# A reordered eight-core transformer kernel: more warm-up products in the head, a second expert layer in quarter arrays, an ordered copy of x's signs

## The chip, the cores and the metric

The kernel runs on the 8 cores of one Trainium2 chip. Each core takes 4 of the 32 sequences and computes them from input to output; the cores don't talk to each other, and each has its own copy of the weights. The metric is the device time in microseconds (us) of the slowest core. In the text TensorE is PE in the profile, VectorE is DVE, ScalarE is ACT, GpSimd is POOL and SyncE is SP, which here only issues DMAs.

## The reference

A sequence x is 512 rows of 128 channels. Five stages follow each other:

1. Binarised convolution: `sign(x)` (+1 where x >= 0, else -1) with `sign(kernel)`, 3 taps, 128 to 64 channels, no padding: 510 rows. Then bias and batch normalisation.
2. `h = h + attention(layernorm(h))`: 8 heads; scores are `q k^T / sqrt(64)` with q, k of 32 channels, softmax over the 510 keys, and context times a 64 x 64 matrix a head.
3. `h = h + mixture(layernorm(h))`: a hidden layer of 256 with exact gelu, a gate over 8 experts, and the chosen expert's 256 x 64 product times its probability.
4. `h = h + linear_attention(layernorm(h))`: causal relu of `q k^T`, divided by the row's number, times v.
5. `h = h + experts(layernorm(h))`: a router picks 2 of 6 experts; each expert has three layers of 64 x 64:

```python
h1 = relu(einsum('bsd,edh->bseh', features, expert_w1) + expert_b1)
h2 = relu(einsum('bseh,ehf->bsef', h1, expert_w2) + expert_b2)
expert_out = einsum('bsef,efo->bseo', h2, expert_w3) + expert_b3
```

The two chosen experts' outputs are added with softmax weights.

## The kernel before

**Tables set the order.** Each engine has a table of steps, written out by hand: `PE_STEPS` (line 88), `DVE_STEPS` (120), `ACT_STEPS` (141), `POOL_STEPS` (162), `SP_STEPS` (170). `scores@0.4` means: step `scores`, sequence b = 0, number k = 4. `steps_of` (178) reads a table, and each engine runs its own list strictly in that order, one function a step; a step first waits on semaphores for what it needs. A step that waits holds up all behind it on its engine. `bank` (536) hands the three PSUM banks `g_bank` round in the order of `PE_STEPS`, and `bank_free` (1311) makes TensorE wait until the step three places back has been read out.

**The head.** At its start TensorE waits for data. `keep_warm` (1324), the step `warm@0.n`, fills that time: n products of the identity matrix with itself, into a bank that nobody reads. They need only the identity, which POOL makes first. DVE's `heads_first` (957) takes the first row off the attention weights as soon as they are loaded, in two halves; `fold_heads` (1332) multiplies Q and K of 4 heads a half. DVE's `signs@0` (1079) turns x of sequence 0 into signs, and `xq@0` (`turn_x`, 1375) transposes them on TensorE. ScalarE's `x_columns` (785) copies the result from PSUM to `xq_t`, and undoes there the order in which x's rows were loaded (row 4q + n lies at partition q, block n): it writes with a stride of 4 elements. `conv@0` (1403) multiplies by the signs of the convolution's kernel (`kernel_signs`, 953). DVE then has the batch normalisation (`batch_norm`, 1083), the layer norm (`moments1`, `centre1`, `parts1`, with `root1` on POOL between), the scales of the heads (`heads_peak`, `heads_tops`, `heads_split`; TensorE's `turn_head_peaks` and `spread_heads` between them), and `z` (`project_head`, 1414) gives the projected heads. The signs of the sequences 1 to 3 are POOL's (708). DVE's `weight_peaks` (988) reduces the other weights; `turn_weight_peaks` and `spread_weights` on TensorE carry the result round.

**The attention.** For a pair of heads p and a block of 128 rows, `max@b.m` (1430) makes the scores with one pass for the row maxima, which DVE's `maxima` (1098) takes, 64 a core; there is one pair of banks for them, so the next `max` waits for the last maximum. Four of these give a pair's `shift`, which goes over TensorE, ScalarE and a DMA of SP (575) into `z_all`. `scores@b.m` (1449) then makes the shifted scores in three passes, on two 64-row halves of the array into `s_bank0` and `s_bank1`; ScalarE's `exp` takes two steps a block; `ctx@b.q` (1464) multiplies the result with the rows, on two column halves of the array into one bank.

**The last stages** of a sequence (`vo`, `hid`, `gate`, `y`, `zl`, `vl`, `lg`, `av`, `rh`, `rl`, `e1`, `e2`, `o`) are mixed into the attention of the next ones; those of b = 2 and b = 3 stand alone at the end. The six experts are three pairs. `e1` (`first_layer`, 1580) makes 128 rows, two experts' 64, a pair. `e2` (`second_layer`, 1585) multiplies by a 128 x 128 matrix in f32 whose two diagonal blocks are the two experts' weights and whose other blocks are zeros; ScalarE's `layer2` (904) adds the bias `eb2` and applies relu. `o` (`third_layer`, 1590) does the third layer for all three pairs, with `e3` built the same way. All these weights lie in one tile, `wide`, loaded as one DMA from `wide_pack`.

**Loads.** SP issues, in this order: x of b = 0, the convolution's weights, x of b = 1, five loads of weights (`wide` the last and largest), then x of b = 2 and b = 3. ScalarE's queue issues the batch normalisation's rows and the attention weights `attn_in`.

Of the kernel before, what the change touches and what calls it, by code (L numbers as in the profile page):

```python
# [93 lines left out]
max@0.13 ctx@0.6 z@1.0 scores@0.8 max@0.14 ctx@0.7 max@0.15 scores@0.9 ctx@0.8 max@1.0 shift@0.3 scores@0.10 ctx@0.9
max@1.1 z@1.1 scores@0.11 max@1.2 ctx@0.10 scores@0.12 max@1.3 z@1.2 ctx@0.11 max@1.4 scores@0.13 shift@1.0 ctx@0.12
max@1.5 scores@0.14 ctx@0.13 max@1.6 scores@0.15 ctx@0.14 max@1.7 scores@1.0 z@1.3 ctx@0.15 scores@1.1 shift@1.1
max@1.8 ctx@1.0 scores@1.2 max@1.9 sums@0 vo@0.0 scores@1.3 max@1.10 vo@0.1 vo@0.2 max@1.11 scores@1.4 vo@0.3
ctx@1.1 scores@1.5 max@1.12 shift@1.2 ctx@1.2 scores@1.6 ctx@1.3 conv@2 scores@1.7 xq@3 ctx@1.4 max@1.13 scores@1.8
xt2@0 ctx@1.5 scores@1.9 max@1.14 hid@0 ctx@1.6 ctx@1.7 xt1@2 max@1.15 scores@1.10 ctx@1.8 z@2.0 gate@0 y@0.0
max@2.0 shift@1.3 y@0.1 max@2.1 scores@1.11 ctx@1.9 max@2.2 ctx@1.10 ctx@1.11 max@2.3 scores@1.12 z@2.1 y@0.2  # L100
shift@2.0 scores@1.13 max@2.4 y@0.3 max@2.5 scores@1.14 z@2.2 ctx@1.12 max@2.6 scores@1.15 ctx@1.13 ctx@1.14
scores@2.0 max@2.7 ctx@1.15 z@2.3 max@2.8 scores@2.1 ctx@2.0 max@2.9 sums@1 scores@2.2 vo@1.0 shift@2.1 vo@1.1
max@2.10 scores@2.3 vo@1.2 vo@1.3 max@2.11 scores@2.4 ctx@2.1 xt3@0 max@2.12 scores@2.5 ctx@2.2 ctx@2.3 max@2.13
scores@2.6 shift@2.2 conv@3 ctx@2.4 max@2.14 scores@2.7 zl@0 ctx@2.5 scores@2.8 vl@0 ctx@2.6 scores@2.9 max@2.15
xt1@3 ctx@2.7 lg@0.0 z@3.0 lg@0.1 scores@2.10 max@3.0 shift@2.3 z@3.1 ctx@2.8 max@3.1 scores@2.11 xt2@1 lg@0.2
lg@0.3 max@3.2 ctx@2.9 scores@2.12 max@3.3 hid@1 ctx@2.10 ctx@2.11 max@3.4 scores@2.13 shift@3.0 z@3.2 av@0 max@3.5
scores@2.14 gate@1 y@1.0 scores@2.15 max@3.6 ctx@2.12 ctx@2.13 max@3.7 scores@3.0 ctx@2.14 ctx@2.15 scores@3.1
max@3.8 y@1.1 shift@3.1 y@1.2 y@1.3 scores@3.2 max@3.9 ctx@3.0 ctx@3.1 max@3.10 scores@3.3 sums@2 z@3.3 vo@2.0
max@3.11 scores@3.4 xt4@0 vo@2.1 vo@2.2 rh@0 scores@3.5 max@3.12 ctx@3.2 ctx@3.3 scores@3.6 max@3.13 shift@3.2
vo@2.3 xt3@1 scores@3.7 max@3.14 ctx@3.4 ctx@3.5 scores@3.8 rl@0 zl@1 vl@1 max@3.15 scores@3.9 ctx@3.6 ctx@3.7  # L110
scores@3.10 lg@1.0 shift@3.3 lg@1.1 ctx@3.8 scores@3.11 ctx@3.9 ctx@3.10 scores@3.12 lg@1.2 xt2@2 lg@1.3 ctx@3.11
scores@3.13 hid@2 ctx@3.12 ctx@3.13 scores@3.14 av@1 e1@0.0 gate@2 scores@3.15 y@2.0 ctx@3.14 ctx@3.15 y@2.1 y@2.2
sums@3 vo@3.0 vo@3.1 y@2.3 vo@3.2 e2@0.0 e1@0.1 vo@3.3 e2@0.1 e1@0.2 xt4@1 warm@0.18 rh@1 e1@1.0 e2@0.2 rl@1 o@0.0
# [13 lines left out]
parts1@2 max@1.14 hid@0 max@1.15 gate@0 shift@1.3 max@2.0 gate_end@0 max@2.1 max@2.2 y@0.0 y@0.1 max@2.3 shift@2.0
y@0.2 max@2.4 max@2.5 y@0.3 max@2.6 moments3@0 max@2.7 centre3@0 max@2.8 parts3@0 shift@2.1 sums@1 max@2.9 vo@1.0
max@2.10 vo@1.1 max@2.11 vo@1.2 vo@1.3 shift@2.2 max@2.12 max@2.13 moments2@1 centre2@1 conv@3 moments1@3 max@2.14
centre1@3 parts1@3 zl@0 max@2.15 parts2@1 lg@0.0 shift@2.3 max@3.0 lg@0.1 max@3.1 lg@0.2 max@3.2 lg@0.3 max@3.3  # L130
shift@3.0 max@3.4 hid@1 av@0 gate@1 max@3.5 max@3.6 max@3.7 shift@3.1 moments4@0 gate_end@1 centre4@0 y@1.0 y@1.1
# [1552 lines left out]
```

## Time and profile before

| | us |
|---|---|
| median of the runs shown | 294.06 (291.78, 294.06, 295.91) |
| the profiled execution | 296.56 |
| span of its slowest core (core 7), first to last instruction | 294.8 |
| spans of the other cores | 288.9 to 292.8 |
| TensorE busy on core 7 | 278.4 (94%) |
| DVE busy on core 7 | 220.4 (75%) |

The profile is of one execution on all 8 cores. The views name a core where it isn't the slowest. A timeline row has its start in us from the span's start, the time until its last instruction ends, the engine, the line of the kernel, the operation, what it writes and reads, its shape, and how many instructions (x22) it joins. Behind the arrow in brackets stands how long the engine was idle before it and what ended that. "PEclk" is the share of full clock that the chip granted TensorE in a stretch. Matmuls overlap in the pipeline, so the length of a row of many is less than their number times the length of one.

### The profile page before, as it was taken

How to read it: one execution, taken by the hardware profiler on the slowest of the kernel's cores; microseconds unless marked ns; L12 is line 12 of the kernel's file. 1: busy time of each engine (PE TensorE's matmuls, PEld its weight loads, DVE VectorE, ACT ScalarE, POOL GpSimd, SP SyncE). 2: the span in 40 equal slices, each digit the busy share in tenths (PEclk: the TensorE clock that was granted, in tenths of full speed). 3: DMA queues.
4: the chain of work that ended last, by engine and by line, in shares of the span. 5: the costliest groups of instructions: out<-in, count | busy, mean ns of one | idle time of the engine just before them, and what ended most of it. 6: DMA issues, size and time to landing. Idle time of an engine off the chain costs nothing.

```text
span 294.8 us, 5720 instructions; the slowest of 8 cores (288.9 to 294.8 us)
## 1 busy us (share of the span) xinstructions
PE 278.4 (94%) x2005; PEld 138.9 (47%) x2005; DVE 220.4 (75%) x567; ACT 164.6 (56%) x279; POOL 139.3 (47%) x269
## 2 busy tenths in 40 slices
...
DMA packets 4276, 4.04 MB, mean 14 GB/s; under 512 B 3128, under 2 KB 3448, under 8 KB 4120
## 3 DMA queue, kind: packets, MB, share of 16 engines
...
q10 hardware_dynamic: 128, 0.20, 0.3%
q14 instruction: 12, 0.10, 0.1%
...
## 4 chain that ended last, share of the span: by engine, by line
PE 69%; DVE 20%; POOL 3%; issue 3%; DMA 2%; ACT 1%; ACTq 0%; POOLq 0%; DVEq 0%
PE g_bank L1307 27%; PE c_bank L1476 18%; PE s_bank L1460 12%; PE m_bank L1307 6%; DVE neg_max L1101 5%; DMA attn_in<-attn_pack 2%; DVE ln_stats L1040 2%; PE s_bank L1329 1%; DVE ln_moments L1043 1%; PE s_bank L1307 1%; DVE o_tmp L1268 1%; POOL vo_tmp L726 1%; DVE att_t L1203 1%; DVE ln_d L1051 1%; PE g_bank L1394 1%
## 5 line engine op out<-in xcount | busy, mean ns | idle before, releaser
L837 ACT ACTIVATE probs<-s_bank,exp_scale 128x512 f32<-128x512 f32 x128 | 81.7, 683 | 52.5 <-PE s_bank L1460 52.0
L1101 DVE TENSOR_REDUCE neg_max<-m_bank 128x2 f32<-128x1020 f32 x64 | 78.0, 1218 | 27.3 <-PE m_bank L1307 26.9
L1476 PE MATMUL c_bank<-probs,xn 128*64 128x512 f32 (+1 forms) x256 | 66.9, 619 | 0.0
L1460 PE MATMUL s_bank<-z_all,xt 64*128 64x512 f16 x384 | 52.8, 381 | 0.3
L720 POOL TENSOR_TENSOR z_all<-z_whole,z_all 128x512 f16<-128x512 f32 x16 | 18.4, 1156 | 41.5 <-ACT z_whole L812 39.9
L704 POOL TENSOR_TENSOR ln_r<-ln_var,minus_half 128x4 f32<-128x4 f32 x16 | 17.4, 1087 | 37.5 <-DVE ln_var L1045 37.5
L1460 PEld LDWEIGHTS s_bank<-z_all,xt 64*128 64x128 f16 x384 | 15.8, 95 | 31.0 <-ACT probs L837 10.5
L1307 PE MATMUL m_bank<-xt,z_all 64*128 64x510 f16 x128 | 25.0, 386 | 2.8 <-DVE neg_max L1101 2.5
L1329 PE MATMUL s_bank<-idb 128*128 128x128 bf16 x300 | 24.3, 245 | 1.6 <-POOL idb L619 1.6
L1476 PEld LDWEIGHTS c_bank<-probs,xn 128*64 128x64 f32 (+1 forms) x256 | 14.0, 136 | 24.6 <-issue 20.6
L1329 PEld LDWEIGHTS s_bank<-idb 128*128 128x128 bf16 x300 | 22.1, 112 | 5.0 <-issue 1.9
L779 ACT ACTIVATE xt<-g_bank 128x512 f16<-128x512 f16 (+1 forms) x16 | 11.3, 703 | 20.5 <-PE g_bank L1399 15.7
L1307 PEld LDWEIGHTS m_bank<-xt,z_all 64*128 64x128 f16 x128 | 6.2, 93 | 30.0 <-DVE neg_max L1101 18.5
L726 POOL TENSOR_TENSOR y_tmp<-y_tmp 128x256 f32<-128x256 f32 x14 | 10.3, 735 | 20.4 <-DVE y_tmp L1182 20.3
L1307 PE MATMUL g_bank<-vo_blocks,context 128*128 128x128 f32 x128 | 16.8, 280 | 0.0
L1307 PEld LDWEIGHTS g_bank<-vo_blocks,context 128*128 128x128 f32 x128 | 15.6, 192 | 2.2 <-issue 1.7
L729 POOL TENSOR_TENSOR o_tmp<-o_tmp 128x192 f32<-128x192 f32 x14 | 8.9, 639 | 15.2 <-DVE o_tmp L1268 15.2
L909 ACT ACTIVATE e_t<-g_bank,wide 128x512 f32<-128x512 f32 x12 | 8.2, 686 | 12.0 <-PE g_bank L1307 11.8
L1307 PE MATMUL g_bank<-mix_hi,hid_lo 128*128 128x8 f16 (+1 forms) x64 | 14.9, 273 | 0.0
L1307 PE MATMUL g_bank<-mix_lo,hid_hi 128*128 128x8 f16 (+1 forms) x64 | 14.9, 273 | 0.0
L1307 PE MATMUL g_bank<-mix_hi,hid_hi 128*128 128x8 f16 (+1 forms) x64 | 14.9, 272 | 0.0
L1182 DVE TENSOR_TENSOR y_tmp<-g_bank,gate 128x512 f32<-128x512 f32 x16 | 10.9, 689 | 4.0 <-PE g_bank L1307 2.5
...
## 6 DMA issues: line engine op xcount, KB each, us to landing
...
z_all<-shift_rows SPq DMA_DIRECT2D x16, 2.0 KB
sum_rows<-context SPq DMA_DIRECT2D x16, 4.0 KB
...
```

Of the source, the lines that this page charges most:

```text
L704: g.tensor_tensor(ln[which - 1]["r"][:], ln[which - 1]["var"][:], minus_half[:], ALU.pow).then_inc(factor_ready[which].sem, 1)
L720: g.tensor_tensor(z_all[:, k, 1, :], z_whole[k % 2][:], z_all[:, k, 0, :], ALU.subtract).then_inc(heads_lo_in.sem, 1)
L726: chain.link(pool, g.tensor_tensor(t[:, 0:4], t[:, 0:4], t[:, 4:8], ALU.add))
L729: chain.link(pool, g.tensor_tensor(t[:, 0:3], t[:, 0:3], t[:, 3:6], ALU.add))
L779: a.activation(dst(b), bank(what, b)[:].bitcast(dt)[:, 0:width], ACT.Copy).then_inc(signal_.sem, 1)
L837: a.activation(probs[m % PROBS][:], s_bank[m % 2][:], ACT.Exp, scale=exp_scale[:, h:h + 1]).then_inc(probs_ready.sem, 1)
L1101: v.tensor_reduce(neg_max[:].rearrange("p (q s t) -> p q s t", q=PAIRS, s=2)[:, p, :, t], m_pair[:, :, 0:T], axis=AX, op=ALU.max, negate=T ...
L1182: v.tensor_tensor(y_tmp[k % 2][:], bank("y", b, k)[:].rearrange("p (e d) -> p e d", e=E0), over(gate[:, k, :, None], [P, E0, D]), ALU.mult ...
L1307: last = t_.matmul(dst, lhs, rhs, start=start and n == 0, stop=n == len(pairs) - 1, skip_group_check=True)
L1329: t_.matmul(s_bank[1][:, 0:P], idb[:], idb[:], start=True, stop=True, skip_group_check=True)
L1460: last = t_.matmul(s_bank[s][:], xt1[b % 2][half(s), x_part, columns(j)], z_all[half(s), p, z_part, :], start=n == 0, stop=n == 2, skip_gr ...
L1476: last = t_.matmul(c_bank[s * D:(s + 1) * D, :], xn1[b % 2][0:keys, j, :], probs[(2 * q + s) % PROBS][0:keys, :], start=j == 0, stop=j == ...
```

## The change

It has four parts.

- **Tables.** `PE_STEPS`, `DVE_STEPS`, `ACT_STEPS`, `POOL_STEPS` and `SP_STEPS` are written anew. In all there are 337 warm-up products instead of 300. In the head, 78, 8, 4, 6, 6, 10, 23, 17, 3, 37, 19, 4, 4, 3 and 6 stand where 56, 22, 15, 10, 10, 8, 18, 19, 11 and 18 stood. `fold_heads@0.0` now precedes `xq@0`; on DVE both halves of `heads_first`, and `kernel_signs`, precede `signs@0`. Later steps are shuffled by a place or a few.
- **Quarter arrays in `e2`.** Each pair's product becomes two of 64 rows by 64 columns, one expert each. For pair 1 (`CROSSED`) the two results change places: the expert of rows 0 to 63 comes out in partitions 64 to 127.
- **Two small tiles** hold pair 1's third-layer weights and second-layer bias with their halves exchanged. Four DMAs behind x on SP's queue load them, with a semaphore `crossed_in`, for which `layer2` (b = 0, pair 1) and `third_layer` (b = 0) wait once; both steps use the exchanged tiles for pair 1.
- **The copy of x's signs** runs over (q, n) instead of (n, q): it reads PSUM with a stride and writes `xq_t` in order.

The head of the tables and the code:

```diff
 PE_STEPS = """
-warm@0.56 xq@0 fold_heads@0.0 spread_bn@0 conv@0 fold_heads@0.1 xq@1 warm@0.22 conv@1 turn_head_peaks@0 warm@0.15
-xt1@0 spread_heads@0 warm@0.10 z@0.0 warm@0.10 max@0.0 turn_wo@0 z@0.1 warm@0.8 max@0.1 z@0.2 warm@0.18 max@0.2
-warm@0.19 max@0.3 fold_model@0 warm@0.11 max@0.4 shift@0.0 warm@0.18 max@0.5 z@0.3 scores@0.0 turn_weight_peaks@0
-max@0.6 scores@0.1 ctx@0.0 max@0.7 scores@0.2 ctx@0.1 max@0.8 shift@0.1 xq@2 scores@0.3 max@0.9 ctx@0.2 scores@0.4
+warm@0.78 warm@0.8 fold_heads@0.0 warm@0.4 xq@0 spread_bn@0 warm@0.6 conv@0 xq@1 warm@0.6 fold_heads@0.1 conv@1
+warm@0.10 turn_head_peaks@0 warm@0.23 spread_heads@0 xt1@0 warm@0.17 z@0.0 turn_wo@0 warm@0.3 max@0.0 warm@0.37
+max@0.1 warm@0.19 max@0.2 z@0.1 warm@0.4 max@0.3 z@0.2 warm@0.4 max@0.4 warm@0.3 shift@0.0 fold_model@0 z@0.3 xq@2
+max@0.5 warm@0.6 scores@0.0 max@0.6 scores@0.1 max@0.7 ctx@0.0 scores@0.2 ctx@0.1 max@0.8 shift@0.1 scores@0.3
+turn_weight_peaks@0 ctx@0.2 max@0.9 scores@0.4 ctx@0.3 max@0.10 scores@0.5 xt1@1 max@0.11 ctx@0.4 scores@0.6
...
-lg@3.0 lg@3.1 warm@0.3 xt4@2 lg@3.2 lg@3.3 rh@2 e1@2.0 o@1.3 rl@2 e1@2.1 av@3 e1@2.2 e2@2.0 e2@2.1 e2@2.2 warm@0.13
-o@2.0 warm@0.8 xt4@3 o@2.1 rh@3 o@2.2 e1@3.0 o@2.3 rl@3 e1@3.1 e2@3.0 e1@3.2 e2@3.1 e2@3.2 warm@0.13 o@3.0 o@3.1
+o@1.1 o@1.2 zl@3 warm@0.11 vl@3 warm@0.4 lg@3.0 lg@3.1 warm@0.3 xt4@2 lg@3.2 lg@3.3 rh@2 o@1.3 e1@2.0 rl@2 e1@2.1
+e1@2.2 av@3 e2@2.0 e2@2.1 e2@2.2 warm@0.16 o@2.0 warm@0.17 xt4@3 o@2.1 rh@3 o@2.2 e1@3.0 o@2.3 rl@3 e1@3.1 e2@3.0
+e1@3.2 e2@3.1 e2@3.2 warm@0.9 o@3.0 o@3.1 o@3.2 o@3.3
 """
 DVE_STEPS = """
-heads_first@0.0 signs@0 heads_first@0.1 kernel_signs@0 conv@0 moments1@0 centre1@0 heads_peak@0 parts1@0
-heads_tops@0 conv@1 heads_split@0.0 heads_split@0.1 max@0.0 moments1@1 max@0.1 max@0.2 wo_turned@0 max@0.3 shift@0.0
-max@0.4 weight_peaks@0 max@0.5 centre1@1 max@0.6 parts1@1 max@0.7 shift@0.1 max@0.8 weight_tops@0 max@0.9 max@0.10
+heads_first@0.0 heads_first@0.1 kernel_signs@0 signs@0 conv@0 moments1@0 centre1@0 heads_peak@0 parts1@0
+heads_tops@0 conv@1 heads_split@0.0 moments1@1 heads_split@0.1 max@0.0 max@0.1 max@0.2 max@0.3 wo_turned@0 shift@0.0
+max@0.4 max@0.5 centre1@1 max@0.6 weight_peaks@0 max@0.7 shift@0.1 max@0.8 parts1@1 max@0.9 weight_tops@0 max@0.10
...
 ACT_STEPS = """
-xq@0 bn_rows@0 xq@1 xt1@0 z@0.0 z@0.1 z@0.2 shift@0.0 exp@0.0 exp@0.1 z@0.3 exp@0.2 exp@0.3 exp@0.4 exp@0.5
+xq@0 bn_rows@0 xq@1 xt1@0 z@0.0 z@0.1 z@0.2 shift@0.0 z@0.3 exp@0.0 exp@0.1 xq@2 exp@0.2 exp@0.3 exp@0.4 exp@0.5
...
 POOL_STEPS = """
-signs@1 root1@0 z_low@0.0 consts@0 signs@2 root1@1 z_low@0.1 z_low@0.2 vo_first@0 split_rows@0 signs@3 z_low@0.3
+signs@1 root1@0 z_low@0.0 root1@1 signs@2 consts@0 z_low@0.1 vo_first@0 z_low@0.2 signs@3 z_low@0.3 z_low@1.0
...
+                for half in range(2):
+                    here, there = slice(half * D, (half + 1) * D), slice((1 - half) * D, (2 - half) * D)
+                    e3_lo, eb2_lo = PACK["e3"][0] + CROSSED * P, PACK["eb2"][0] + CROSSED
+                    sp.dma_start(e3_crossed[here, :], wide_pack[there, e3_lo:e3_lo + P]).then_inc(crossed_in, 16)
+                    sp.dma_start(eb2_crossed[here, :], wide_pack[there, eb2_lo:eb2_lo + 1]).then_inc(crossed_in, 16)
...
-                a.activation(xq_t[:, 0:T_IN].rearrange("c (q n) -> c n q", n=NB),
-                             bank("xq", b)[:].bitcast(BF16)[:, 0:T_IN].rearrange("c (n q) -> c n q", n=NB),
+                a.activation(xq_t[:, 0:T_IN].rearrange("c (q n) -> c q n", n=NB),
+                             bank("xq", b)[:].bitcast(BF16)[:, 0:T_IN].rearrange("c (n q) -> c q n", n=NB),
...
+                if b == 0 and k == CROSSED:
+                    act.wait_ge(crossed_in, 16 * 4)
                 a.activation(e2_t[:, k, :], bank("e2", b, k)[:], ACT.Relu,
-                             bias=eb2_c[:, k:k + 1]).then_inc(layer2_in.sem, 1)
+                             bias=eb2_crossed[:] if k == CROSSED else eb2_c[:, k:k + 1]).then_inc(layer2_in.sem, 1)
...
-                product(bank("e2", b, k)[:], [(e2_w[:, k, :], e1_t[:, k, :])]).then_inc(layer2_ready.sem, 1)
+                for s in range(2):
+                    rows_, cols_ = slice(s * D, (s + 1) * D), slice(s * D, (s + 1) * D)
+                    to = slice((1 - s) * D, (2 - s) * D) if k == CROSSED else cols_
+                    last = product(bank("e2", b, k)[to, :], [(e2_w[rows_, k, cols_], e1_t[rows_, k, :])])
+                last.then_inc(layer2_ready.sem, 1)
...
+                    if b == 0:
+                        pe.wait_ge(crossed_in, 16 * 4)
...
-                    last = product(G[:, columns(p)], [(e2_t[:, p, columns(k)], e3_w[:, p, :])], start=False)
+                    last = product(G[:, columns(p)], [(e2_t[:, p, columns(k)],
+                                                       e3_crossed[:] if p == CROSSED else e3_w[:, p, :])], start=False)
```

## Rows read from the trace of the kernel before

**Rows 1.** Spans and mean granted TensorE clock of three of the cores.

```profile
core 1: 288.9 us, clock 1.000
...
core 5: 292.8 us, clock 0.979
...
core 7: 294.8 us, clock 0.974
```

**Rows 2.** Windows of core 7, TensorE alone: window, its length, busy time (instructions), clock.

```profile
core 7: us, PE busy (x), PEclk, DMA share, GB/s
...
10.00:14.00 4.00, 4.00 (x27) 0.50 0.94 319
```

**Rows 3.** Timeline of core 7: the head up to `scores@0.4`.

```profile
1.62 5.57 PE L1329 MATMUL s_bank<-idb 128*128 128x128 bf16 x56 [1.62 <-POOL idb L619]
...
7.42 0.17 DVE L962 COPY q_first<-attn_in 32x24 f32<-32x24 f32 x1 [7.42 <-DMA attn_in<-attn_pack]
...
8.51 0.41 DVE L1081 TENSOR_SCALAR x_sign<-x_in 128x512 bf16<-128x512 f32 x1
...
9.06 0.38 PE L1383 MATMUL g_bank<-idb,x_sign 128*128 128x128 bf16 x4 [1.87 <-DVE x_sign L1081]
...
9.48 1.30 ACT L789 ACTIVATE xq_t<-g_bank 128x512 bf16<-128x512 bf16 x1 [5.98 <-PE g_bank L1383]
...
14.65 2.55 PE L1329 MATMUL s_bank<-idb 128*128 128x128 bf16 x22
...
45.14 0.82 PE L1460 MATMUL s_bank<-z_all,xt 64*128 64x512 f16 x6
```

**Rows 4.** Timeline of core 1: the same stretch.

```profile
1.62 5.27 PE L1329 MATMUL s_bank<-idb 128*128 128x128 bf16 x56 [1.62 <-POOL idb L619]
...
5.71 0.90 SPq L546 DMA_DIRECT2D x_in<-x  x2
5.77 0.94 DVE L963 TENSOR_TENSOR attn_in<-attn_in,q_first 32x768 f32<-32x768 f32 x1
...
7.20 0.38 PE L1383 MATMUL g_bank<-idb,x_sign 128*128 128x128 bf16 x4 [0.30 <-DVE x_sign L1081]
7.51 1.10 PE L1307 MATMUL s_bank<-attn_in 32*128 32x64 f32 x8
...
7.85 0.24 DVE L955 TENSOR_SCALAR k_sign<-conv_in_w 128x192 bf16<-128x192 f32 x1
...
10.86 1.39 PE L1329 MATMUL s_bank<-idb 128*128 128x128 bf16 x22
...
23.10 1.22 DVE L1101 TENSOR_REDUCE neg_max<-m_bank 128x2 f32<-128x1020 f32 x1 [0.49 <-PE m_bank L1307]
...
27.06 10.52 SPq L578 DMA_DIRECT2D z_all<-shift_rows  x2
...
39.22 0.82 PE L1460 MATMUL s_bank<-z_all,xt 64*128 64x512 f16 x6
```

**Rows 5.** Timeline of core 0, TensorE alone: its first 56 products.

```profile
1.62 6.01 PE L1329 MATMUL s_bank<-idb 128*128 128x128 bf16 x56 [1.62 <-POOL idb L619]
```

**Rows 6.** Timeline of core 7 near the end: a copy of ScalarE without stride.

```profile
265.26 0.60 ACT L779 ACTIVATE xt<-g_bank 128x512 f16<-128x512 f16 x1 [2.33 <-PE g_bank L1399]
```

**Rows 7.** Windows of core 7 from 38 to 230 us, TensorE alone: their sum.

```profile
sum 192.00, PE 190.61; mean PE 19.06
```

**Rows 8.** Chain of waits of core 1: start, us until the next, what.

```profile
61.43 0.32 PE m_bank L1307 x2
61.75 0.65 PE s_bank L1460 x6
...
69.63 1.01 PE c_bank L1476 x4
70.64 0.75 PE s_bank L1460 x6
```

**Rows 9.** Timeline of core 7, TensorE alone: a second layer of today.

```profile
281.93 1.02 PE L1307 MATMUL g_bank<-e_t,wide 128*128 128x512 f32 x2
```

More of the change, by code:

```diff
@@ L44 @@
 EP = E1 // 2
+CROSSED = 1
 SLOTS = H0 * NB
@@ L94 @@
[L94 to L113, printed above, removed]
@@ new lines @@
+scores@0.9 max@0.15 ctx@0.8 scores@0.10 shift@0.3 max@1.0 ctx@0.9 scores@0.11 max@1.1 z@1.2 ctx@0.10 max@1.2
+scores@0.12 ctx@0.11 max@1.3 scores@0.13 ctx@0.12 max@1.4 scores@0.14 ctx@0.13 shift@1.0 max@1.5 scores@0.15
+ctx@0.14 z@1.3 max@1.6 scores@1.0 ctx@0.15 max@1.7 scores@1.1 ctx@1.0 shift@1.1 max@1.8 scores@1.2 sums@0 vo@0.0
+max@1.9 scores@1.3 vo@0.1 vo@0.2 scores@1.4 ctx@1.1 vo@0.3 max@1.10 scores@1.5 ctx@1.2 max@1.11 scores@1.6 ctx@1.3
+shift@1.2 conv@2 scores@1.7 max@1.12 xq@3 ctx@1.4 scores@1.8 ctx@1.5 xt2@0 max@1.13 scores@1.9 hid@0 ctx@1.6
@@ new lines @@
+ctx@2.5 ctx@2.6 max@2.14 scores@2.8 xt1@3 ctx@2.7 scores@2.9 max@2.15 z@3.0 lg@0.0 lg@0.1 scores@2.10 max@3.0 xt2@1
+lg@0.2 shift@2.3 ctx@2.8 max@3.1 scores@2.11 z@3.1 lg@0.3 ctx@2.9 max@3.2 scores@2.12 hid@1 max@3.3 ctx@2.10
+ctx@2.11 scores@2.13 max@3.4 av@0 gate@1 shift@3.0 scores@2.14 max@3.5 y@1.0 z@3.2 scores@2.15 max@3.6 y@1.1
+scores@3.0 max@3.7 ctx@2.12 ctx@2.13 ctx@2.14 ctx@2.15 scores@3.1 max@3.8 y@1.2 scores@3.2 max@3.9 y@1.3 shift@3.1
+sums@2 max@3.10 scores@3.3 ctx@3.0 ctx@3.1 ctx@3.2 ctx@3.3 scores@3.4 max@3.11 vo@2.0 z@3.3 vo@2.1 scores@3.5
@@ new lines @@
+max@3.12 vo@2.2 shift@3.2 xt4@0 ctx@3.4 scores@3.6 max@3.13 rh@0 xt3@1 vo@2.3 max@3.14 scores@3.7 rl@0 zl@1 max@3.15
+scores@3.8 ctx@3.5 ctx@3.6 scores@3.9 ctx@3.7 vl@1 shift@3.3 scores@3.10 ctx@3.8 ctx@3.9 scores@3.11 ctx@3.10 lg@1.0
+lg@1.1 scores@3.12 ctx@3.11 xt2@2 lg@1.2 lg@1.3 scores@3.13 hid@2 ctx@3.12 ctx@3.13 scores@3.14 av@1 e1@0.0 gate@2
+scores@3.15 y@2.0 ctx@3.14 ctx@3.15 y@2.1 y@2.2 sums@3 vo@3.0 vo@3.1 y@2.3 vo@3.2 e2@0.0 e1@0.1 vo@3.3 e2@0.1 e1@0.2
+xt4@1 warm@0.10 rh@1 e2@0.2 e1@1.0 rl@1 o@0.0 xt2@3 o@0.1 hid@3 o@0.2 warm@0.16 o@0.3 e2@1.0 warm@0.15 gate@3 e1@1.1
@@ L127 @@
[L127 to L131, printed above, removed]
@@ new lines @@
+max@0.4 max@0.5 centre1@1 max@0.6 weight_peaks@0 max@0.7 shift@0.1 max@0.8 parts1@1 max@0.9 weight_tops@0 max@0.10
+max@0.11 shift@0.2 max@0.12 max@0.13 max@0.14 weight_scales@0 max@0.15 shift@0.3 max@1.0 max@1.1 max@1.2 max@1.3
+max@1.4 shift@1.0 max@1.5 max@1.6 max@1.7 shift@1.1 causal_scales@0 max@1.8 sums@0 vo@0.0 vo@0.1 vo@0.2 max@1.9
+vo@0.3 max@1.10 max@1.11 shift@1.2 moments2@0 centre2@0 conv@2 max@1.12 parts2@0 moments1@2 centre1@2 max@1.13
+parts1@2 max@1.14 hid@0 max@1.15 gate@0 shift@1.3 max@2.0 gate_end@0 max@2.1 y@0.0 y@0.1 max@2.2 max@2.3 shift@2.0
```

81 lines of the change are left out of this document (44 added, 37 removed).

## The prediction

> **What bounds the kernel now.** I read the spans of the cores first. The metric is the slowest core, and the cores don't agree: core 1 takes 288.9 us at a mean granted clock of 1.000, core 5 takes 292.8 at 0.979 and core 7 takes 294.8 at 0.974 [rows 1]. All do the same work, so the next question is where the late ones lose it. The windows of core 7 show a granted clock of 0.50 from 10 to 14 us [rows 2], the lower of the two levels (1.2 GHz of 2.4), and 22 warm-up products at 14.65 take 2.55 us there [rows 3] against 1.39 on core 1 [rows 4]. Before that clock fell, core 7's TensorE had run its 56 warm-up products to 7.2 us and then waited for the signs of x: DVE got the attention weights at 7.42, had the signs at 8.92, and TensorE turned them from 9.06 [rows 3]. Core 1 turned them at 7.20 [rows 4] and kept the full clock.
>
> The timeline then gives two marks. X is the start of `xq@0`: 7.20 on core 1, 9.06 on core 7. S is the start of `scores@0.4`: 39.22 and 45.14 [rows 3, 4]. From S to the end both cores take the same 249.7 us (288.9 - 39.22; 294.8 - 45.14). So core 7's 5.9 us are lost before S: 1.9 because X is late, 4.0 between X and S, at half clock for much of it. Between X and S the path is mostly DVE (a maximum is 1.22 us, and each waits up to 0.49 for the next product from TensorE, [rows 4]); behind S TensorE is the bound, busy 190.6 of 192 us from 38 to 230 [rows 7]. A change to the head moves the end by what it moves S.
>
> **The change, part by part.** The sum is made for the profiled execution: 296.56 us, 1.7 us more than its slowest span. The runs shown have their median at 294.06 and reach from 291.78 to 295.91, which fits a head that loses now more, now less clock.
>
> *Warm-up products ahead of X.* 78 + 8 instead of 56 stand ahead of `fold_heads@0.0`, which now stands ahead of `xq@0`, with 4 more between. TensorE works in order, so all of them are on the path to X. A product takes 0.107 us at first (56 in 6.01 on core 0, [rows 5]) and 0.056 at full clock (22 in 1.39, less about 0.2 for the last to end, over 21, [rows 4]). The 30 extra come at full clock: 1.7 us. `fold_heads@0.0` is 1.05 (8 in 1.10, [rows 4]), the 4 products 0.2. The 57th product would start at 6.7 on core 1, 7.5 on core 0, 7.05 on core 7 (start and length of the 56, [rows 3, 4, 5]). So TensorE reaches `xq@0` at 6.7 + 1.7 + 1.05 + 0.2 = 9.7 on core 1, 10.5 on core 0, 10.0 on core 7.
>
> *DVE's order.* Both halves of `heads_first` and `kernel_signs` now precede the signs: from the landing of the weights 0.2 + 0.95 + 0.95 + 0.25 + 0.4 with 0.15 between them, 2.9 us [rows 3, 4]. On core 7 that is 7.42 + 2.9 = 10.3, later than TensorE's 10.0. On cores where the weights land before 7 it is hidden behind the products. So X becomes 9.7 (core 1, +2.5), 10.5 (core 0) and 10.3 (core 7, +1.2). This part costs every core; only the clock pays it back.
>
> *The clock.* TensorE now has no hole between 1.62 and X, and of the 2 us in which core 7 waited nothing is left. I take the full clock from then on for all cores; core 1 shows what X to S takes at full clock: 32.0 us.
>
> *Ordered copy of the signs.* ScalarE's copy writes with stride today and takes 1.30 us [rows 3]; a copy of as many f16 elements without stride takes 0.60 [rows 6]. The new one writes in order and reads PSUM with stride, which no row shows. Bounds: 0.60, and 1.30 with the read as dear as the write. I take 0.65, nearest to the row without stride: X to S loses 0.65 once (the copy for b = 1 hides behind DVE; those for 2 and 3 behind TensorE).
>
> *The order from X to S.* The same steps stand before S in both tables. `moments1@1` moves ahead of the first maximum, the seven reductions of `weight_peaks` behind `max@0.6`, `parts1@1` behind `max@0.8`: each still fills one wait between two maxima, so the number of unfilled waits stays. `z@0.3` and `xq@2` now precede `max@0.5` and hold it back by some 0.45, and `turn_weight_peaks` no longer stops TensorE in front of `max@0.6`, which gives about as much back. On POOL the same steps (`consts`, `signs@2`, `root1@1`) stand ahead of `z_low@0.1` in both tables, so `shift@0.1`, which waits for it, is not held. Net 0, with 1 us either way. X to S: 32.0 - 0.65 = 31.4.
>
> *Four loads behind x on SP's queue.* SP issues a load in 0.45 us (two in 0.90, [rows 4]): 1.8 us, done by about 9; SP's next work, `shift@0.0`, comes at 27.06 today, and the small loads are wanted only at b = 0's experts, behind 220 us. Both added waits on `crossed_in` are long satisfied. Cost 0; without that cover it would be one DMA's wait, once.
>
> *Behind S.* The work is the same, TensorE has no room, and an order can't shorten it except by switches between array shapes: `scores` behind a maximum (64 rows both) takes 0.65 us, behind a context 0.75 [rows 8], 0.1 for a switch. I count 187 changes of shape in the old table and 182 in the new one: -0.5 us.
>
> *Quarter-array second layer.* Today one is two f32 instructions, 0.43 apart, 0.86 us of TensorE (1.02 with its end, [rows 9]). New: four instructions, two quarters. Bounds: 0.86, both quarters side by side at no cost; 1.72, one after the other. The nearest row is a context: four f32 instructions on two halves of the array in 1.01 [rows 8]. I take 1.01: +0.15 each. Pairs 0 and 1 use different quarters and could overlap, but only `e2@2.0` and `e2@2.1` follow each other, and there DVE's chain to `xt4@3` ends last. The three of b = 3 are on the path: +0.45; the other nine stand beside DVE's work or warm-up products.
>
> **Sum.** Core 0: 10.5 + 31.4 + 249.7 = 291.6; core 7: 291.4; core 1: 290.8. The slowest, 291.6 - 0.5 + 0.45 + 1.7 = 293.2 us: 3.3 below the profiled execution, 0.9 below the median. Core 1 gets slower by 1.9 us and core 7 faster by 3.4; the slowest sets the time.
>
> **Rivals.**
> *The clock still falls.* Between X and the first maxima TensorE still waits (for the copy, for POOL's signs of b = 1, for the reduction of the heads), with only 6, 6, 10 and 23 products between. For it: core 7's clock stayed at 0.50 [rows 2] through `xq@1` and the 22 products behind it, so work of that kind didn't bring it back at once. Against: the hole ahead of X, the longest, is gone. Price: half of the 4.0 us that core 7 lost between X and S: 293.2 + 2.0 = 295.2.
>
> *The new order fills the waits.* If the reordered DVE steps fall into the five waits of 0.49 between the first maxima, S comes 2.4 us earlier: 290.8. For: the steps were moved to just there. Against: their number is the same.
>
> *The quarters run one after the other.* This is the slower side. The scores' two row halves overlap, but write two banks, `s_bank0` and `s_bank1`; the contexts' two halves overlap in one bank, but are column halves. No row has two row halves in one bank, as `e2` now does. Price: 0.86 more than today for each of the 12. For b = 3 and b = 2 all six on the path, 5.2 us (b = 2's because 17 products now stand where 8 stood ahead of `xt4@3`, and use up what was free); of the 5.2 of the other six I take a quarter, 1.3, as most stand beside DVE's chain. Less the 0.45 counted above: 293.2 + 6.1 = 299.3. It decides against the kernel before once four instructions take over 1.15 us. The Trainium skill has a rule for it ("TensorEngine Tiling (Array Packing)", Restrictions and Gotchas): different row tiles write to different PSUM banks and cannot use the same bank at the same time. By that rule the result would be this rival's time; no row here shows the case, and the column halves that do share a bank speak neither way.
>
> **How the numbers follow.** My forecast has 0.50 (its own range 291.8 to 294.6: X to S 1 us either way, the copy up to 0.65 more). The clock still falls 0.22 (295.2, up to 297 if it falls long), order fills the waits 0.18 (290.8), quarters in turn 0.07 (299.3), something unseen 0.03. From 290.2 to 296.6 leaves out the last two, and some of the clock's and the order's ends. A measurement of this kernel can tell about 2% from no change: 288.2 to 299.9. Nearly all cases lie within, 0.92; faster 0.03 (the order and a tail that I misjudge together); slower 0.05 (quarters in turn with more of them on the path, or the clock lost in several places).
>
> **What would show it.** Right: all cores within about 1.5 us of each other, near 291; PEclk without a 5 in the first slices; `xq@0` near 10 us; the copy near 0.65; S near 41 on every core; 249.7 us behind it; four instructions of one `e2` within about 1.1 us. Wrong: a granted clock of 0.50 between 10 and 20 us on some core; S below 39.5 (the order) or above 43; `e2` at 1.7 or more.

## The result, and the profile after

The changed kernel takes 298.72 us, the median of four executions from 298.1 to 299.76; that is 5.5 us above the forecast of 293.2 and outside its range. The ratio to the kernel before is 1.017, with a 95% interval of 1.0115 to 1.0224, so the change makes the kernel slower, by 1.7%; whether by as much as 2% stays open. This ratio compares only the fast executions, medians 299.01 and 294.06, and leaves out the profiled one of 298.43 us, whose two dies differ by over 1%, and one of the kernel before of 334.1 us.

The spans by core of the changed kernel, to be read beside [rows 1]:

```profile
core: us from the first to the last instruction, mean granted TensorE clock
core 0: 296.4 us, clock 0.970
core 1: 296.0 us, clock 0.969
core 2: 294.6 us, clock 0.981
core 3: 290.6 us, clock 0.995
core 4: 291.1 us, clock 0.996
core 5: 295.0 us, clock 0.981
core 6: 292.0 us, clock 0.998
core 7: 291.3 us, clock 0.997
```

There are three kinds: four cores near 291, two near 294.8, two near 296.2, each with its own clock. The other three executions have the same three kinds of spans, on other cores each time (near 291, 294.7 and 296.5). The windows of core 0 show where its clock went:

```profile
core 0: us, PE busy (x) PEld busy (x) DVE busy (x) ACT busy (x) POOL busy (x), PEclk, DMA share, GB/s
10.00:12.00 2.00, 1.15 (x20) 0.90 (x20) 0.78 (x2) 0.73 (x2) 1.90 (x1) 1.00 0.95 302
12.00:16.00 4.00, 3.80 (x32) 3.52 (x33) 2.12 (x12) 0.60 (x1) 1.20 (x2) 0.52 0.43 136
16.00:19.00 3.00, 3.00 (x31) 2.94 (x29) 2.66 (x8) 0.00 (x0) 0.00 (x0) 0.50 0.00 0
...
29.00:32.50 3.50, 2.04 (x17) 0.85 (x14) 2.98 (x5) 2.17 (x4) 3.23 (x8) 1.00 0.00 0
32.50:43.00 10.50, 9.41 (x39) 3.47 (x39) 6.74 (x14) 4.37 (x8) 6.57 (x7) 0.51 0.01 3
```

The granted clock falls twice to 0.50, the 1.2 GHz level: near 12 us and again near 32.5. Cores 0 and 1 have both falls, 2 and 5 the second alone, 3, 4, 6 and 7 neither. Ahead of each, TensorE stood idle: it was busy 1.15 of 2.0 us ahead of the first and 2.04 of 3.5 ahead of the second. The timeline of core 0 shows what it waited for:

```profile
9.54 0.39 PE L1396 MATMUL g_bank<-idb,x_sign 128*128 128x128 bf16 x4
...
12.20 0.58 PE L1396 MATMUL g_bank<-idb,x_sign 128*128 128x128 bf16 x4 [1.05 <-POOL x_sign L722]
12.58 0.84 PE L1342 MATMUL s_bank<-idb 128*128 128x128 bf16 x6
13.35 1.97 PE L1320 MATMUL s_bank<-attn_in 32*128 32x64 f32 x8
...
28.83 0.39 PE L1342 MATMUL s_bank<-idb 128*128 128x128 bf16 x4
29.78 0.39 PE L1320 MATMUL m_bank<-xt,z_all 64*128 64x510 f16 x2 [0.56 <-DVE neg_max L1114]
...
31.58 0.39 PE L1320 MATMUL m_bank<-xt,z_all 64*128 64x510 f16 x2 [0.65 <-DVE neg_max L1114]
31.90 0.34 PE L1342 MATMUL s_bank<-idb 128*128 128x128 bf16 x3
32.58 0.27 PE L1459 MATMUL g_bank<-id,shift 128*128 128x128 f16 x1 [0.34 <-DVE shift L1125]
...
39.41 1.46 PE L1473 MATMUL s_bank<-z_all,xt 64*128 64x512 f16 x6 [1.00 <-ACT probs L847]
40.66 0.63 PE L1320 MATMUL m_bank<-xt,z_all 64*128 64x510 f16 x2
41.22 1.88 PE L1489 MATMUL c_bank<-probs,xn 128*64 128x512 f32 x4
```

First `xq@1` waits 1.05 us for POOL's signs of b = 1. Then, between `max@0.2` and `max@0.5`, only 4, 4 and 3 warm-up products stand where 19, 11 and 18 stood, and 0.56, 0.65 and 0.34 us stay empty. The second fall then lies on the first scores and contexts: the four products of a `ctx` take 1.88 us, against 1.08 at full clock (from 43.79). All eight cores have these four idle rows, so the rows alone don't settle on which core the clock falls.

By the prediction's two marks, X (start of `xq@0`) and S (start of `scores@0.4`):

| us | X | X to S | S to end |
|---|---|---|---|
| predicted | 9.7 to 10.5 | 31.4 | 249.65 |
| cores 3, 4, 6, 7 | 9.06 to 10.59 | 32.5 | 248.9 |
| cores 2, 5 (second fall) | 10.27, 10.56 | 35.45 | 248.9 |
| cores 0, 1 (both falls) | 9.54, 9.30 | 38.0, 37.8 | 248.9 |

So the second fall costs 2.9 us and the first 2.4 to 2.6, and the cores without any are still 1.1 over the forecast between X and S.

### The profile page after: what moved, and what is told of

It is laid out like the page before. It is cut to its first block, busy times and chain, and to the rows that moved or that the text cites. A ratio compares the mean times of both kernels' runs of the same rounds, so it can differ in the third digit from the quotient of the medians.

```text
span 296.4 us, 5837 instructions; the slowest of 8 cores (290.6 to 296.4 us)
## 1 busy us (share of the span) xinstructions
PE 280.8 (95%) x2060; PEld 137.8 (47%) x2066; DVE 220.8 (74%) x567; ACT 161.7 (55%) x279; POOL 138.7 (47%) x269
## 4 chain that ended last, share of the span: by engine, by line
PE 82%; DVE 11%; issue 3%; ACT 2%; POOL 1%; POOLq 0%; DVEq 0%; ACTq 0%
PE g_bank L1320 30%; PE c_bank L1489 21%; PE s_bank L1473 16%; PE m_bank L1320 6%; PE s_bank L1342 4%; DVE neg_max L1114 2%; DVE ln_stats L1053 1%; PE s_bank L1320 1%; DVE o_tmp L1281 1%; PE g_bank L1412 1%; PE g_bank L1459 1%; DVE ln_moments L1056 1%; POOL x_sign L722 1%; DVE part_sum L1148 1%; PE g_bank L1614 1%
## 5 line engine op out<-in xcount | busy, mean ns | idle before, releaser
L1489 PE MATMUL c_bank<-probs,xn 128*64 128x512 f32 (+1 forms) x256 | 66.1, 618 | 0.0
L1473 PE MATMUL s_bank<-z_all,xt 64*128 64x512 f16 x384 | 53.6, 386 | 1.3 <-ACT probs L847 1.0
L1473 PEld LDWEIGHTS s_bank<-z_all,xt 64*128 64x128 f16 x384 | 15.5, 95 | 31.6 <-ACT probs L847 13.5
L1342 PE MATMUL s_bank<-idb 128*128 128x128 bf16 x337 | 26.7, 240 | 1.6 <-POOL idb L629 1.6
L736 POOL TENSOR_TENSOR y_tmp<-y_tmp 128x256 f32<-128x256 f32 x14 | 10.3, 734 | 36.2 <-DVE y_tmp L1195 36.2
L1342 PEld LDWEIGHTS s_bank<-idb 128*128 128x128 bf16 x337 | 23.4, 109 | 6.6 <-issue 3.5
L736 POOL TENSOR_TENSOR vo_tmp<-vo_tmp 128x256 f32<-128x256 f32 x14 | 10.5, 747 | 12.5 <-DVE vo_tmp L1140 12.5
L1140 DVE TENSOR_TENSOR vo_tmp<-g_bank,inv_sums 128x512 f32<-128x512 f32 x16 | 11.0, 688 | 6.5 <-PE g_bank L1320 6.4
L817 ACT ACTIVATE z_all<-g_bank 128x512 f16<-128x512 f32 x16 | 9.5, 596 | 9.9 <-PE g_bank L1320 9.9
```

The source lines that it names most:

```text
L736: chain.link(pool, g.tensor_tensor(t[:, 0:4], t[:, 0:4], t[:, 4:8], ALU.add))
L817: a.activation(z_all[:, k, 0, :], bank("z", b, k)[:], ACT.Copy, scale=ZS).then_inc(heads_hi_in.sem, 1)
L1140: v.tensor_tensor(vo_tmp[k % 2][:], bank("vo", b, k)[:].rearrange("p (h d) -> p h d", h=H0), over(inv_sums[b % 2][:, :, k:k + 1], [P, H0, ...
L1342: t_.matmul(s_bank[1][:, 0:P], idb[:], idb[:], start=True, stop=True, skip_group_check=True)
L1473: last = t_.matmul(s_bank[s][:], xt1[b % 2][half(s), x_part, columns(j)], z_all[half(s), p, z_part, :], start=n == 0, stop=n == 2, skip_gr ...
L1489: last = t_.matmul(c_bank[s * D:(s + 1) * D, :], xn1[b % 2][0:keys, j, :], probs[(2 * q + s) % PROBS][0:keys, :], start=j == 0, stop=j == ...
```

## The experiments

Each ratio is to the kernel before, run beside it. On nearly every core of every kernel the clock also falls in the last 5 us; S to the end takes the same whenever that begins, and it is left out. The first three experiments add one thing after another to the changed kernel.

**late_fill** fills the empty rows between the maxima.

```diff
-z@0.1 warm@0.4 max@0.3 z@0.2 warm@0.4 max@0.4 warm@0.3 shift@0.0
+z@0.1 warm@0.13 max@0.3 z@0.2 warm@0.14 max@0.4 warm@0.8 shift@0.0
```

> The changed kernel with 13, 14 and 8 warm-up products in place of 4, 4 and 3 between max@0.2 and shift@0.0: as many as TensorE's idle rows there (0.56, 0.65 and 0.34 us) hold at 0.056 us each. Theory (TensorE's idle stretches between the maxima bring the clock down from about 31 to 42 us): no core shows a granted clock of 0.50 behind 25 us; X to S is 32.5 us on a core that also keeps the clock before 20 us, and about 35 where it falls at 12 us; slowest span 292 to 294.5, time 293.5 to 296.5. Rival (the late fall has another cause, such as the products of float32 in scores and contexts): the fall stays, slowest span about 296.5, time about 298.5. Rival (the products hold the maxima back): no fall, but X to S is over 33.5 us on every core.

Measured: 295.24 us, ratio 1.0027 (0.9997 to 1.0058). No core falls behind 25 us. X to S is 32.6 on the four cores that keep the clock and 35.0 to 35.2 on the four that fall at 12 us; the slowest span is 293.7. The theory holds; neither rival does. The same windows on core 1, which in the changed kernel had both falls:

```profile
29.00:32.50 3.50, 3.34 (x34) 2.10 (x32) 2.66 (x4) 1.62 (x4) 3.35 (x5) 1.00 0.02 5
32.50:43.00 10.50, 8.66 (x58) 2.56 (x58) 9.77 (x17) 6.42 (x12) 4.95 (x4) 1.00 0.01 2
```

TensorE is busy 3.34 of 3.5 us where it was 2.04 on core 0, and keeps 1.00.

**both_fill** also fills the wait for POOL.

```diff
-conv@0 xq@1 warm@0.6 fold_heads@0.1
+conv@0 warm@0.17 xq@1 warm@0.6 fold_heads@0.1
```

> As late_fill, and 17 more warm-up products ahead of xq@1, where TensorE sits idle for 1.05 us until POOL has the signs of b = 1. Theory (that wait, with what follows, brings the clock down at about 12 us on some cores): no core falls to 0.50 before the tail; X to S 32.5 us on all eight; spans 290.6 to 292.0, time 292.3 to 293.7. Rival (the early fall comes from the f32 product fold_heads@0.1 and the short products of the convolutions, not from the wait): some cores still fall at 12 us and stand near 294.4; time near 296.

Measured: 293.81 us, ratio 0.9971 (0.9939 to 1.0003); ten executions between 293.46 and 293.95. All eight cores keep the clock, X to S is 32.5, and the spans are 290.7 to 292.0. So 41 products in places where TensorE waited take some 5 us off the time (298.72 to 293.81; the ratio goes from 1.017 to 0.997). The theory holds; the time is 0.1 above the band expected.

**both_moments_back** puts one DVE step back.

```diff
-heads_split@0.0 moments1@1 heads_split@0.1 max@0.0 max@0.1
+heads_split@0.0 heads_split@0.1 max@0.0 moments1@1 max@0.1
```

> As both_fill, and DVE's moments1@1 behind max@0.0 again, as in the kernel before, where it filled DVE's wait for the next product. Theory (the new order put it on the path ahead of the first maximum, 1.13 us, and made exp_scale fall beside POOL's z_low, 1.01 us in place of 0.17): X to max@0.0 falls from 13.0 to about 11.1 us and, as only half a microsecond of wait between the first two maxima is there to take it in, X to S falls from 32.5 to about 31.2; time 291 to 292.5. Rival (the first maxima wait for other things): X to S stays within 0.3 of 32.5 and the time within 0.3 of both_fill.

Measured: 292.34 us, ratio 0.9928 (0.9897 to 0.9959); X to DVE's `max@0.0` 11.0, X to S 31.1, as the theory has it. The timeline of DVE and POOL ahead of the first maximum, in the changed kernel (core 3):

```profile
18.35 0.61 DVE L1053 BATCH_NORM_STATS2 ln_stats<-h 128x6 f32<-128x64 f32 x4
18.99 0.38 DVE L1056 BATCH_NORM_AGGREGATE ln_moments<-ln_stats 128x2 f32<-128x6 f32 x4
...
20.18 1.26 POOL L730 TENSOR_TENSOR z_all<-z_whole,z_all 128x512 f16<-128x512 f32 x1 [6.10 <-ACT z_whole L822]
20.46 1.01 DVE L994 TENSOR_SCALAR exp_scale<-sigma 128x8 f32<-128x8 f32 x1
...
22.07 1.22 DVE L1114 TENSOR_REDUCE neg_max<-m_bank 128x2 f32<-128x1020 f32 x1
```

and in this experiment (core 3):

```profile
19.94 0.17 DVE L994 TENSOR_SCALAR exp_scale<-sigma 128x8 f32<-128x8 f32 x1
20.12 0.56 DVE L995 TENSOR_TENSOR a_w<-a_nrm,a_w 64x384 f16<-64x384 f32 x1
20.71 1.22 DVE L1114 TENSOR_REDUCE neg_max<-m_bank 128x2 f32<-128x1020 f32 x1
20.78 1.16 POOL L730 TENSOR_TENSOR z_all<-z_whole,z_all 128x512 f16<-128x512 f32 x1 [6.09 <-ACT z_whole L822]
```

`moments1@1` delays the first maximum by 1.1 us itself and pushes `exp_scale` beside POOL's `z_low`, where it takes 1.01 us in place of 0.17 and ends as POOL ends (21.47 against 21.44). The Trainium skill ("SBUF — State Buffer", SBUF: two separate sides) has an exclusive lock on a port pair that GpSimd shares with VectorE operations in a two-port mode or with two SBUF inputs: whichever starts first keeps the pair for its whole instruction, and the other fully blocks. The start and end times of the two rows agree with that; whether `exp_scale` runs in such a mode no run shows.

**copy_only** is the kernel before with the ordered copy, **copy_undone** the experiment above with the strided one (in both: `c n q` and `c q n` exchanged in the ScalarE copy).

> The kernel before with the ordered copy of the signs of x and nothing else. As predicted: the copy takes 0.60 in place of 1.31 us, and X to S is 31.3 us in place of 32.0 on cores that keep the full clock. Rival (the copy was beside DVE's work, as kernel_signs ends at 8.1 and the second half of the heads gates the maxima): X to S stays 32.0. The clock may fall on more or fewer cores, as TensorE's wait for the copy is 0.7 us shorter; time 290 to 296.

> both_moments_back with the strided copy of the signs again (1.31 us in place of 0.60). Theory (with fold_heads@0.0 ahead of xq@0 nothing but the copy stands between xq@0 and conv@0, so the copy is on the path in the new order, as it was not in the old one, where copy_only gained nothing): X to S 31.8 in place of 31.1, spans 290.3 to 291.3, time 293.0. Rival (the copy is hidden here too, behind spread_bn and bn_rows): X to S within 0.15 of 31.1, time within 0.2 of both_moments_back.

Measured: copy_only 294.35 us, ratio 0.9993 (0.9956 to 1.0029); the copy takes 0.60, and X to S stays 31.95 on core 3, which keeps the clock. The rival holds, not the prediction. copy_undone 293.41 us; X to S 31.85, 0.73 more than with the ordered copy, and S to the end 249.2 to 249.3, 0.3 more; here the theory holds. The timeline of copy_only on core 3 shows what hid the copy:

```profile
7.50 0.38 PE L1383 MATMUL g_bank<-idb,x_sign 128*128 128x128 bf16 x4 [0.28 <-DVE x_sign L1081]
7.82 1.10 PE L1307 MATMUL s_bank<-attn_in 32*128 32x64 f32 x8
7.92 0.60 ACT L789 ACTIVATE xq_t<-g_bank 128x512 bf16<-128x512 bf16 x1 [4.42 <-PE g_bank L1383]
8.85 0.48 PE L1307 MATMUL m_bank<-bn_diag,ones 64*128 64x128 f32 x2
9.31 0.51 PE L1307 MATMUL g_bank<-k_sign,xq_t 128*128 128x64 bf16 x12
```

The copy ends at 8.52, and with the stride (1.31 us) would have ended at 9.23, but TensorE reaches `conv@0` only at 9.31, as `fold_heads@0.0` and `spread_bn` stand between. The new table has `fold_heads@0.0` ahead of `xq@0`, and there the copy is on the path.

**quarters_only** is the kernel before with the quarter arrays alone (the diff of `second_layer`, `layer2`, `third_layer` and the loads). **quarters_straight** is both_moments_back without the crossing:

```diff
-to = slice((1 - s) * D, (2 - s) * D) if k == CROSSED else cols_
+to = cols_
```

> The kernel before with the quarter-array second layer alone (crossed pair 1, its four loads and two waits), step tables and copy as before. The profile of the changed kernel shows the two quarters of each product starting within 0.02 us of each other, four instructions in 1.06 us from first start to last end, where two took 1.02. As predicted: from scores@0.4 to the end 249.7 us in the kernel before, now 249.7 + 0.15 = 249.8 (only the three products of b = 3 on the path, 0.05 us each). Rival (the tail waits longer for the second half of each quarter pair, as the predicted 0.15 each): 250.1. Rival (the quarters overlap better than two full products, and give the 0.8 us that the changed kernel gained behind S): 248.9. Time 290 to 296 as the head's clock falls.

> both_moments_back without the crossing: pair 1 writes its own row halves and third_layer reads the plain e3; results are the same numbers. Theory: pairs 0 and 1 of b = 2, which start all eight instructions within 0.5 us when crossed, now use the same two quarters and run one after the other, as the second instruction of a quarter does today: 0.95 us from the first start of e2@2.0 to the last start of e2@2.1's first half in place of 0.01. From S to the end at most 0.1 us more, as DVE's chain to xt4@3 covers it; time within 0.2 of both_moments_back. Rival (b = 2's pairs are on the path): S to the end 0.5 us more.

Measured: quarters_only 295.15 us, ratio 1.0022 (0.9975 to 1.0069); S to the end 250.1 to 250.25 against 249.65 to 249.72, so +0.5, above the predicted 249.8 and nearest to the first rival. quarters_straight 292.61 us; S to the end 249.1 to 249.2, 0.2 more than crossed, between the theory's 0.1 and the rival's 0.5. The three `e2` of b = 2 in the timeline; of the kernel before (core 3):

```profile
266.03 3.03 PE L1307 MATMUL g_bank<-e_t,wide 128*128 128x512 f32 x6
```

of the changed kernel (core 3):

```profile
267.39 2.06 PE L1320 MATMUL g_bank<-e_t,wide 64*64 64x512 f32 x12
```

of quarters_straight (core 2):

```profile
267.26 2.79 PE L1320 MATMUL g_bank<-e_t,wide 64*64 64x512 f32 x12
```

In the changed kernel twelve instructions of some 0.6 us each end 2.06 us after the first start. Pairs 0 and 1 start their first four within 0.02 us, on all four quarters; uncrossed, pair 1 starts 0.91 behind pair 0. The 0.5 of quarters_only builds up at b = 0, 1 and 2 (`e2@0.2` is 0.2 late against `scores@3.15`, `e2@2.0` 0.5) and stays; the three of b = 3 add nothing.

**front_56** has 56 products ahead of `fold_heads@0.0` again, in both_moments_back (`warm@0.78` becomes `warm@0.48`).

> both_moments_back with 56 warm-up products ahead of fold_heads@0.0 in place of 86. Theory (the 30 extra hold TensorE at work until the weights have landed, and keep the clock): X comes 1 us earlier where the weights land before 6 us, but TensorE waits up to 1.5 us ahead of X on cores whose weights land after 7 us; these fall to 0.50 at about 10 to 12 us and end near 293; time 292 to 295. Rival (the products behind X keep the clock alone): no core falls, X 8.2 to 9.5 on most, slowest span about 290.2 (late weights), time 291.5 to 292.

Measured: 292.93 us (291.33 to 294.77). Six cores keep the clock and end at 288.6 to 289.2, 1 us earlier; the two whose weights land after 7.1 us (cores 0 and 7) wait 0.61 and 0.92 us ahead of `fold_heads@0.0`, fall at 11.0 and 10.3, and end near 291.1, not 293. The theory names the right cores, but the length of the wait isn't what sets them apart: cores 5 and 6, whose weights land at 6.4 us, wait longer (1.09 and 1.17 us) and keep the clock. On cores 0 and 5:

```profile
8.38 1.10 PE L1320 MATMUL s_bank<-attn_in 32*128 32x64 f32 x8 [0.61 <-DVE attn_in L976]
7.68 1.10 PE L1320 MATMUL s_bank<-attn_in 32*128 32x64 f32 x8 [1.09 <-DVE attn_in L976]
```

The 30 extra products cost the six cores 1 us and save the two.

**before_starved** gives the kernel before the counts of the changed one: 4, 4 and 3 for 19, 11 and 18 between `max@0.2` and `max@0.5`.

> The kernel before with 4, 4 and 3 warm-up products in place of 19, 11 and 18 between max@0.2 and max@0.5, the counts of the changed kernel. Theory (too little work between the maxima of b = 0 brings the clock down, in whichever order): granted clock 0.50 from about 27 to 32 us on for 7 to 10 us on most of the eight cores, X to S about 35 us or more on them, time 296 to 299, like the changed kernel. Rival (the late fall of the changed kernel needs its other changes, such as z@0.1 to z@0.3 moved among the maxima): the clock falls no more than in the kernel before; time within 1 of its median, 294.4.

Measured: 294.39 us, ratio 1.0006 (0.9967 to 1.0044). The clock falls on all eight cores, from between 26 and 31 us on, for 10.2 us on four of them and 3.4 to 6.8 on the others, nearly as the theory has it; but the time is the rival's. Two windows of core 0:

```profile
26.00:29.00 3.00, 1.59 (x11) 0.58 (x8) 2.34 (x5) 0.27 (x1) 3.00 (x4) 0.50 0.00 0
29.00:32.50 3.50, 2.99 (x11) 0.50 (x10) 3.50 (x9) 0.72 (x2) 3.35 (x4) 0.50 0.00 1
```

Here the fall begins while DVE sets the pace and TensorE has room (1.59 of 3.0 us), and X to S becomes 32.0 to 34.6, not 35. My expected price was wrong: it depends on the work under the half clock. Falls of equal length show it. One of 3.4 us costs nothing over 28.2 to 31.6 (core 1, X to S 32.0) but 1.0 over 31.8 to 35.2 (core 0 of copy_only, 33.0). One of 10.2 us costs 1.5 from 26.0 on (core 0, 33.5), but 2.9 from 30.8 on (core 2 of the changed kernel), where it covers the first scores and contexts.

**signs_first**, **signs_filled** and **front70_signs** look for a faster head, from both_moments_back. The first two put `signs@0` ahead of `heads_first@0.1` and `xq@0` ahead of both `fold_heads` (6, then 18 products between them); the third has 70 products in front and only DVE's `signs@0` moved.

> both_moments_back with the signs of x ahead of heads_first@0.1 on DVE, as in the kernel before, and xq@0 directly behind the 86 warm-up products; fold_heads@0.0 and @0.1 stand behind conv@0, xq@1 behind both, with 30 warm-up products among them in place of 39. Theory (fold_heads@0.0 ahead of xq@0 only delays X, and xq@1 ahead of fold_heads@0.1 only waits for POOL): X 8.0 to 9.4, 1.2 us earlier than in both_moments_back; X to S 31.1; slowest span 288.7 to 289.5; time 290.4 to 291.3. Rival (the copy then comes ahead of other work that is late, or the clock falls, as less stands between X and the first maximum): X to S 32 or more, or a granted clock of 0.50 at 10 to 16 us, time 292 or more.

> signs_first with 18 warm-up products in place of 6 between fold_heads@0.0 and fold_heads@0.1, 0.67 us more on the path to the first maximum. Theory (the one core that fell in signs_first at 13.4 us did so for the small products of the heads and convolutions before it): no core falls, X to S 31.9, slowest span 289.7 to 290.0, time 291.2 to 291.7. Rival (12 products are too few, or the fall comes from the hole ahead of X on cores with late weights): some executions still fall, median 292.5 or more, single ones up to 295.

> both_moments_back with 70 warm-up products ahead of fold_heads@0.0 in place of 86, and the signs of x ahead of heads_first@0.1 on DVE. X is 0.9 us earlier where TensorE sets it (8.2 to 9.7), and 2.3 us behind the landing of the weights where they land late. Theory (a hole of under 1.2 us ahead of fold_heads@0.0 on the late cores is short enough, as fold_heads@0.0 and 27 products follow): no core falls, slowest span about 290.0, time 291.4 to 291.9. Rival (late cores fall as in front_56): slowest span about 291, time 292.3 to 294.

Measured: signs_first 292.94 us (291.13 to 294.32). X is 7.7 to 8.9 on the eight cores and X to S 31.3 to 31.8 on seven, but core 1, whose weights land last (7.29 us), falls at 13.4, as the rival has it. Its timeline has no idle row between `xq@0` at 8.92 and there, only small products (`fold_heads`, 32 rows) and 16 warm-up ones. signs_filled 291.62 us (291.33 to 296.47): none falls in its profile, but in another execution, of which there is no trace, a single core ended at 294.6 us with a mean clock of 0.978, which looks like such a fall. So neither side is settled, and the added products are no sure cure. front70_signs 291.51 us (291.42 to 291.82, four executions), ratio 0.9885 (0.9827 to 0.9943): no core falls before 286 us, spans 288.6 to 289.6, as the theory has it. It has the changed kernel's quarters and copy, and by its ratio is some 1.1% below the kernel before.

## Why the prediction was wrong

On core 0 the sum was 10.5 + 31.4 + 249.65 + 1.7 = 293.2; it came out as 9.54 + 38.02 + 248.86 + 2.01 = 298.43.

- **X.** 9.06 to 10.59 against 9.7 to 10.5: near enough, though the weights landed at 5.5 to 6.5 us on all eight cores, so the late landing that the sum provides for (7.42 us) didn't come up in this profile.
- **The clock: the step that failed.** "I take the full clock from then on for all cores" looked only at the hole ahead of X. That is gone, and the added products do close it: in both_moments_back core 7 gets its weights only at 7.81 us and has neither a wait there nor a fall. But the new table left two other holes, one at `xq@1` and one where 4, 4 and 3 products replaced 19, 11 and 18. The first was named under the rival "the clock still falls"; the second nowhere, though the counts were in the diff. late_fill and both_fill show that in this order the falls need these two holes: filled, 2.9 and 2.4 to 2.6 us come back. That rival came true, at more than twice its price of 2.0 us and above its upper end of 297. The trace of the kernel before already had a warning that the prediction passed over, a second fall on cores 5, 6 and 7 (core 6 from 32.0 to 35.4 us):

```profile
core 6: us, PE busy (x), PEclk, DMA share, GB/s
...
30.00:34.00 4.00, 2.19 (x13) 0.75 0.00 0
34.00:38.00 4.00, 4.00 (x21) 0.82 0.00 0
```

On core 6 X to S is 33.0 us. On cores 0, 2 and 4, which have only the early fall of 3.4 us that core 6 has too, it is 32.0, as on cores 1 and 3 with neither. So not all of core 7's 4.0 us go back to the hole ahead of X, as the prediction had it.

- **The order from X to S, mis-sized.** "Each still fills one wait between two maxima" missed that `moments1@1` left such a wait for the path ahead of the first maximum: 1.1 us, and 0.84 beside POOL, of which 1.4 reach S where net 0 was forecast. With it back, X to S is 31.1, against 31.4 predicted.
- **The copy.** It takes 0.60 us where 0.65 was taken for it, and saves 0.73 us of X to S in the new order, against 0.65. In the old order it is worth nothing, which the prediction didn't see; `fold_heads@0.0` behind `xq@0` hid it. In the new order it gives another 0.3 behind S; "behind TensorE" was wrong there.
- **Behind S.** Predicted -0.5 + 0.45, measured -0.8. If the parts add up, that is +0.5 for the quarters and -0.3 for the copy, which leaves -1.0 for the order, twice the term. "TensorE has no room" overlooked small waits. The windows, before (core 3):

```profile
40.00:69.00 29.00, 28.26 (x171) 7.77 (x167) 19.59 (x30) 21.55 (x38) 17.04 (x24) 1.00 0.01 2
69.00:117.00 48.00, 47.78 (x320) 17.69 (x318) 37.80 (x84) 33.25 (x56) 22.61 (x44) 1.00 0.01 2
117.00:164.00 47.00, 46.77 (x341) 19.46 (x339) 36.05 (x72) 34.20 (x59) 16.35 (x25) 1.00 0.01 1
```

and after (core 3):

```profile
40.00:69.00 29.00, 28.73 (x172) 7.95 (x170) 20.88 (x35) 21.37 (x38) 13.58 (x19) 1.00 0.01 1
69.00:117.00 48.00, 47.92 (x322) 17.65 (x320) 37.39 (x79) 32.14 (x56) 22.98 (x46) 1.00 0.01 2
117.00:164.00 47.00, 47.00 (x344) 19.80 (x342) 38.85 (x90) 34.94 (x62) 15.10 (x23) 1.00 0.01 1
```

TensorE's idle time falls from 1.19 to 0.35 us; with the strided copy back (copy_undone, core 3) it is 0.70 over the same windows, so the order fills about 0.5 and the copy 0.35. How the rest of the order's 1.0 divides between shape switches and other things wasn't tried.

- **The quarters.** The sum of 0.45 was right by luck, as its place was not: predicted at b = 3, measured at b = 0 to 2. The rival "one after the other" is refuted. The rule of the Trainium skill ("TensorEngine Tiling (Array Packing)", Restrictions and Gotchas), that different row tiles can't use one PSUM bank at once, is not what the timeline shows: here two row halves wrote different partitions of one bank and started within 0.02 us of each other. The case in which they write the same partitions wasn't run.

Why, in one execution of the changed kernel, some cores fell and others didn't stays open. The holes were needed for the falls but don't decide them alone: all eight cores had them.
